# Spreading per-token norm factors over the partitions on TensorE, with new instruction orders, in a transformer block with conditioned norms

**Profiler page.** One profiled execution on the slowest core, in us unless ns is written; L12 is line 12 of the kernel. 1 busy time (PEld: TensorE's weight loads), 2 busy tenths in 40 slices (PEclk: granted clock), 3 DMA queues, 4 the chain that ended last, 5 costly groups with the idle time before them and its releaser, 6 DMA issues.

```text
span 1063.4 us, 24070 instructions
## 1 busy us (share of the span) xinstructions
PE 935.2 (88%) x8988; PEld 797.0 (75%) x8988; DVE 668.0 (63%) x1082; ACT 555.2 (52%) x1255; POOL 458.6 (43%) x394
## 2 busy tenths in 40 slices
PE   5668898979979799797998989989898998979898
PEld 4457686868868588686877878878687886868787
DVE  3737586574865648566575866657476575757743
ACT  4536455544555456454565555556455555644542
POOL 4345335353443434434353443535344353532533
PEclk9769998998989999898999999999899999989999
DMA  4210011011100001101011110101011011100000
GB/s 172 81 30 21 31 38 34 2 40 30 39 30 16 25 28 39 30 20 30 20 40 30 39 30 20 30 20 40 30 39 30 1 39 30 40 10 1 21 21 20
DMA packets 31354, 34.05 MB, mean 32 GB/s; under 512 B 9056, under 2 KB 26656, under 8 KB 31200
## 3 DMA queue, kind: packets, MB, share of 16 engines
q1 hardware_dynamic: 31104, 33.59, 10.2%
q10 hardware_dynamic: 224, 0.10, 0.0%
HBM read 25.27 MB, written 8.42 MB: 32 GB/s over the span
## 4 chain that ended last, share of the span: by engine, by line
PE 68%; issue 14%; ACT 6%; POOL 5%; DVE 3%; DMA 2%; ACTq 1%; POOLq 0%; DVEq 0%; SPq 0%
PE ps L1080 6%; PE ps L1219 6%; PE ps L1081 6%; PE ps L1082 6%; PE ps L1220 5%; PE ps L1225 5%; PE ps L1235 4%; PE ps L1238 4%; PE ps L1236 4%; PE ps L1191 4%; PE ps L1108 3%; PE ps L1181 3%; PE ps L1206 3%; PE ps L1109 3%; PE ps L1111 3%
## 5 line engine op out<-in xcount | busy, mean ns | idle before, releaser
L285 POOL TENSOR_TENSOR h_lo<-h,h_hi 128x512 fp32r<-128x512 f32 x128 | 164.0, 1286 | 165.6 <-ACT h_hi L512 161.7
L291 POOL TENSOR_TENSOR probs<-probs,recip 128x512 f32<-128x512 f32 x128 | 140.2, 1095 | 214.3 <-DVE recip L823 157.8
L834 DVE SCALAR_TENSOR_TENSOR shared<-shared,ps 128x512 f32<-128x512 f32 x128 | 87.6, 685 | 161.0 <-ACT shared L507 159.9
L1080 PE MATMUL ps<-out_w_hi,h_hi 128*128 128x256 f32 x512 | 149.8, 293 | 6.2 <-issue 5.6
L1081 PE MATMUL ps<-out_w_lo,h_hi 128*128 128x256 f32 x512 | 148.1, 289 | 3.2 <-issue 3.2
L1082 PE MATMUL ps<-out_w_hi,h_lo 128*128 128x256 f32 x512 | 147.4, 288 | 0.0
L512 ACT CAST h_hi<-h 128x512 fp32r<-128x512 f32 x128 | 79.1, 618 | 92.9 <-DVE h L841 92.0
L507 ACT ACTIVATE shared<-ps 128x512 f32<-128x512 f32 x128 | 76.4, 597 | 94.5 <-PE ps L1225 91.7
L1219 PE MATMUL ps<-xn_hi,gate_w_hi 128*128 128x512 f32 x256 | 116.2, 454 | 2.6 <-DVE shared L834 1.2
L1220 PE MATMUL ps<-xn_hi,gate_w_lo 128*128 128x512 f32 x256 | 106.4, 416 | 5.0 <-issue 5.0
L1081 PEld LDWEIGHTS ps<-out_w_lo,h_hi 128*128 128x128 f32 x512 | 100.7, 197 | 11.1 <-issue 9.2
(11 more groups left out here) (92 smaller groups left out, 2048.9 us busy)
## 6 DMA issues: line engine op xcount, KB each, us to landing
x_in<-in_x SPq DMA_DIRECT2D x16, 512.0 KB, 3.4
xT_in<-in_xT SPq DMA_DIRECT2D x16, 512.0 KB, 3.3
out<-result SPq DMA_DIRECT2D x15, 512.0 KB, 3.0
inv_all<-inv_rows SPq DMA_DIRECT2D x15, 256.0 KB, 5.0
shared<-in_attT SPq DMA_DIRECT2D x1, 1024.0 KB, 7.6
shared<-in_gateT SPq DMA_DIRECT2D x1, 1024.0 KB, 9.5
shared<-in_hidT SPq DMA_DIRECT2D x1, 1024.0 KB, 4.9
shared<-in_outT SPq DMA_DIRECT2D x1, 1024.0 KB, 5.7
```

What stands on the lines that cost most here:

```text
L285: nc.gpsimd.tensor_tensor(h_lo[:, j % KEPT, :], h[:, j % 2, :], h_hi[:, j % KEPT, :].bitcast(F32), ALU.subtract).then_inc(h_lo_done, 1)
L291: nc.gpsimd.tensor_tensor(own, own, recip[:, p % TOGETHER, :].unsqueeze(2).to_broadcast([P, SEQS, L]), ALU.mult).then_inc(divided, 1)
L834: nc.vector.scalar_tensor_tensor(act_g[:, :], act_g[:, :], 1.0, ps[:, GATE, :], ALU.add, ALU.mult).then_inc(silu_done, 1)
L1080: nc.tensor.matmul(dst, a_hi, b_hi, start=first, stop=False, skip_group_check=skip)
```

**Starting point.**

| what | before |
|---|---|
| median of 3 runs | 1056.92 us (1055.09 to 1058.74) |
| profiled execution, its own time / its span | 1065.48 / 1063.4 us |
| TensorE matmul busy | 935.2 us, 88% |
| VectorE / ScalarE / GpSimd busy | 668.0 / 555.2 / 458.6 us |
| mean granted TensorE clock | 0.947 |
| chain that ended last | PE 68%, issue 14%, ACT 6%, POOL 5% |

**Reference program.**

```python
def _tc_rmsnorm(x, t, gw, gb, bw, bb):
    g = (t @ gw.T + gb)[:, None, :]
    b = (t @ bw.T + bb)[:, None, :]
    inv_rms = jax.lax.rsqrt(jnp.mean(x * x, axis=-1, keepdims=True) + EPS)
    return g * x * inv_rms + b
...
x1 = x + _attention(_tc_rmsnorm(x, t, g1w, g1b, b1w, b1b), Wq, Wk, Wv, Wo)   # 16 heads of 16
y = x1 + _swiglu(_tc_rmsnorm(x1, t, g2w, g2b, b2w, b2b), gate_w, hid_w, out_w)
return x + y      # x is (128, 64, 256), hidden width 1024, all float32
```

**Change tried.** The store and the load of the factors are removed. TensorE spreads the factors of every tile, from tile 2 on into the bank HIDDEN of the feed-forward, between `hidden(u, 4)` and the attention's first value product, which now waits for `scale_rows`. `row_maxima` waits for the `shift` of the pair four before. The orders of all four engines are changed.

```diff
-                    sp.wait_ge(inv1_done, t + 2)
-                    sp.dma_start(inv1_rows.rearrange("k p -> p k"), inv1[:, :],
-                                 allow_slow_non_contiguous=True).then_inc(inv1_out, 16)
-                    sp.wait_ge(inv1_out, 16 * t + 16)
-                    sp.dma_start(inv1_all[:, :], inv1_rows.rearrange("k p -> (k p)").unsqueeze(0).to_broadcast([P, TOK])
-                                 ).then_inc(inv1_in, 16)
...
+        def spread_bank(u):
+            if isinstance(u, int) and u <= 1:
+                return PAIR + 3 * u
+            return HIDDEN
...
             def scale_rows(u):
 
                 dve.wait_ge(xT_loaded, 16 * u + 16)
-                if alone(u):
-                    dve.wait_ge(inv1_mm, 1)
-                    factors = ps[:, PAIR, :]
-                else:
-                    dve.wait_ge(inv1_in, 16 * u)
-                    factors = inv1_all[:, :]
+                dve.wait_ge(inv1_mm, u + 1)
+                factors = ps[:, spread_bank(u), :]
...
             def row_maxima(t, p):
                 dve.wait_ge(score_mm, ROUNDS * t + p // TOGETHER + 1)
+                wait(dve, shift_done, PAIRS * t + p - TOGETHER + 1)
...
-            def spread_factors():
-
-                pe.wait_ge(inv1_done, 1)
+            def spread_factors(u):
+
+                pe.wait_ge(inv1_done, u + 1)
+                if not alone(u):
+                    wait(pe, h_done, CHUNKS * (u - 2) + 5 if not isinstance(u, int) or u > 1 else 0)
+                if isinstance(u, int) and u == 1:
+                    pe.wait_ge(probsT_done, TOGETHER)
                 for k in range(BLK):
-                    last = nc.tensor.transpose(ps[:, PAIR, k * P:(k + 1) * P],
+                    last = nc.tensor.transpose(ps[:, spread_bank(u), k * P:(k + 1) * P],
                                                inv1[:, k:k + 1].to_broadcast([P, P]), ident)
                 last.then_inc(inv1_mm, 1)
...
                     else:
                         pe.wait_ge(h_done, CHUNKS * (t - 1) + 5)
+                        if ahead:
+                            pe.wait_ge(scaled1, t + 2)
```

The order of TensorE in a tile of the loop:

```diff
                 hid(u, 1)
-                down(u, 0)
+                transpose_probs(t, 0)
                 gate(u, 2)
                 hid(u, 2)
-                transpose_probs(t, 0)
-                transpose_probs(t, 1)
+                down(u, 0)
                 gate(u, 3)
                 hid(u, 3)
+                down(u, 1)
+                gate(u, 4)
+                hid(u, 4)
+                transpose_probs(t, 1)
                 transpose_probs(t, 2)
                 transpose_probs(t, 3)
-                gate(u, 4)
-                hid(u, 4)
+                spread_factors(t + 1)
+                gate(u, 5)
                 scores(t, 1)
                 values_probs(t, 0)
-                gate(u, 5)
-                down(u, 1)
                 down(u, 2)
+                gate(u, 6)
                 down(u, 3)
+                hid(u, 5)
                 down(u, 4)
-                hid(u, 5)
                 transpose_probs(t, 4)
                 transpose_probs(t, 5)
-                transpose_probs(t, 6)
-                gate(u, 6)
                 hid(u, 6)
                 project_q(t + 1, 0)
+                gate(u, 7)
+                transpose_probs(t, 6)
                 transpose_probs(t, 7)
                 project_k(t + 1, 0)
+                project_q(t + 1, 1)
                 values_probs(t, 1)
-                project_q(t + 1, 1)
-                gate(u, 7)
+                project_k(t + 1, 1)
                 project_out(t, ahead)
                 hid(u, 7)
-                project_k(t + 1, 1)
+                project_v(t + 1, 1)
                 down(u, 5)
-                project_v(t + 1, 1)
+                down(u, 6)
                 transpose_norm2(t, 0)
                 transpose_norm2(t, 1)
                 project_v(t + 1, 0)
-                down(u, 6)
                 down(u, 7)
```

More of the change, by code:

```diff
@@ L138, in conditioned_block @@
         x_loaded, xT_loaded, x_res_done, stored = sem("x_loaded"), sem("xT_loaded"), sem("x_res_done"), sem("stored")
-        inv1_out, inv1_in, inv1_mm = sem("inv1_out"), sem("inv1_in"), sem("inv1_mm")
+        inv1_mm = sem("inv1_mm")
         ms1_done, mse1_done, inv1_done, scaled1 = map(sem, ["ms1_done", "mse1_done", "inv1_done", "scaled1"])
@@ L292, in divide @@
                                         ALU.mult).then_inc(divided, 1)
-            inverse_rms(0, ms1, ms1_done, mse1, mse1_done, inv1, inv1_done, scaled1, 0)
+            inverse_rms(0, ms1, ms1_done, mse1, mse1_done, inv1, inv1_done, inv1_mm, 0)
             def low_weights(n, lo, hi, piece):
@@ L318, in next_inverse @@
             def next_inverse(t):
-                inverse_rms(t + 1, ms1, ms1_done, mse1, mse1_done, inv1, inv1_done, inv1_out, 16 * t)
+                inverse_rms(t + 1, ms1, ms1_done, mse1, mse1_done, inv1, inv1_done, inv1_mm, t + 1)
             def inverse2(t):
@@ L332, in first_tile @@
                 u = t - 1
+                low_hid_weights()
                 divide(t, 0)
@@ L336, in first_tile @@
                 divide(t, 3)
+                divide(t, 4)
                 next_inverse(t)
-                divide(t, 4)
                 divide(t, 5)
@@ L341, in first_tile @@
                 divide(t, 7)
-                low_hid_weights()
                 low_norm1(t + 1, 0)
@@ L351, in steady_tile @@
                 sum_of_inputs(u)
+                divide(t, 0)
                 low_hidden(u, 0)
-                divide(t, 0)
+                low_hidden(u, 1)
                 divide(t, 1)
-                low_hidden(u, 1)
+                low_hidden(u, 2)
                 divide(t, 2)
@@ L358, in steady_tile @@
                 next_inverse(t)
-                low_hidden(u, 2)
                 low_hidden(u, 3)
+                low_hidden(u, 4)
+                low_norm1(t + 1, 0)
                 divide(t, 4)
-                low_hidden(u, 4)
                 divide(t, 5)
+                low_norm1(t + 1, 1)
                 divide(t, 6)
-                low_norm1(t + 1, 0)
-                low_norm1(t + 1, 1)
                 divide(t, 7)
@@ L378, in last_tile @@
                 divide(t, 1)
+                low_hidden(u, 1)
                 divide(t, 2)
                 divide(t, 3)
-                low_hidden(u, 1)
+                low_hidden(u, 2)
                 sum_of_inputs(u)
-                low_hidden(u, 2)
                 divide(t, 4)
+                low_hidden(u, 3)
                 divide(t, 5)
-                low_hidden(u, 3)
-                low_hidden(u, 4)
                 divide(t, 6)
                 divide(t, 7)
+                low_hidden(u, 4)
                 low_hidden(u, 5)
+                low_hidden(u, 6)
                 inverse2(t)
-                low_hidden(u, 6)
                 low_hidden(u, 7)
@@ L398, in after_last @@
                 low_hidden(u, 0)
+                sum_of_inputs(u)
                 low_hidden(u, 1)
                 low_hidden(u, 2)
-                sum_of_inputs(u)
                 low_hidden(u, 3)
@@ L564, in first_tile @@
                 u = t - 1
+                high_hid_weights()
                 exp(t, 0)
@@ L572, in first_tile @@
                 keep_transposed(t, 1)
+                exp(t, 4)
+                keep_transposed(t, 2)
                 squares1(t + 1)
-                keep_transposed(t, 2)
-                exp(t, 4)
                 keep_transposed(t, 3)
                 exp(t, 5)
-                high_hid_weights()
                 exp(t, 6)
@@ L581, in first_tile @@
                 keep_transposed(t, 4)
+                exp(t, 7)
+                second_norm1(t + 1)
                 keep_transposed(t, 5)
-                exp(t, 7)
+                high_norm1(t + 1, 0)
+                keep_transposed(t, 6)
+                high_norm1(t + 1, 1)
+                keep_transposed(t, 7)
                 high_out_weights()
[L585 to L588, removed]
                 high_attention(t, 1)
-                high_norm1(t + 1, 1)
+                first_queries(t + 1)
                 first_keys(t + 1)
-                first_queries(t + 1)
                 squares2(t)
@@ L603, in steady_tile @@
                 exp(t, 0)
+                tanh(u, 1)
                 high_hidden(u, 0)
-                tanh(u, 1)
                 exp(t, 1)
                 keep_input(t)
+                tanh(u, 2)
+                keep_transposed(t, 0)
                 exp(t, 2)
                 high_hidden(u, 1)
-                tanh(u, 2)
+                high_hidden(u, 2)
+                tanh(u, 3)
                 exp(t, 3)
-                keep_transposed(t, 0)
+                squares1(t + 1)
+                tanh(u, 4)
                 keep_transposed(t, 1)
-                tanh(u, 3)
-                squares1(t + 1)
-                high_hidden(u, 2)
                 keep_transposed(t, 2)
```

(188 more changed lines are left out.)

2 lines of the change are left out of this document (removed).

**Effect.** Faster: a run takes 7.4% less time than it did.

The kernel after takes 978.02 us (median of 4 runs, 977.82 to 980.2) against 1056.37 us before (4 runs, 1055.09 to 1058.74): 0.9261 of the time, 95% interval 0.9239 to 0.9282. It is 78 us faster. The profiled execution took 977.82 us.

What follows compares the result with a forecast made beforehand. TensorE, busy 88% of the span, was taken as the bound. Gains of 60, 21 and 5 us less 7 for transposes make 79 at best; less 7 of returning waits, 72 off 1056.9: 985 us, range 958 to 1018.

Steps and rivals of the forecast that it cites:

- TensorE's instruction stream held up behind the store: In each tile, TensorE's unexplained idle time was read as its instructions being delayed by the slow store of the factors.
- The strongest way to the other side: Stops belong to the loop's code and stay; transposes and a new stall are added: about 1074 us; chance of slower 0.04.
- Stops: TensorE's unexplained idle time, 45.3 us before the probability-value matmuls, about 60 us with smaller groups, goes with the store.
- Clock: Matmuls after a stop pass at 0.41 instead of 0.28 us; estimated loss 1.5 us per tile, 21 us over 14 tiles.
- First tile: The 7.7 us wait for the next tile's normed input shrinks by perhaps 5 us, without the round trip.
- Transposes: Four added per tile in place of store and load cost 0.44 us, 7 us over 15 tiles.
- The wait of the value products for the scaling: New wait of the value matmuls in each tile; a gate chunk and the scores between should hide most of it.
- Returning waits: Some idle time comes back as waits on division or casts, about half a microsecond per tile, 7 us in all.
- The new orders may also win a little: The changed engine orders might give a small extra gain; no size was stated.

**Why the prediction was right.**

**The main cause.** The kernel before stored 512 factors of 4 bytes in each tile as 512 separate pieces. While that store ran, over 8 us, TensorE stopped amid runs of matmuls that wait for nothing, 60.1 us in the whole span, and went on at about the moment at which the store had landed and the load that waits for it was issued: within 0.6 us of it in 11 of the 13 tiles that show a stop. With the old orders and the whole round trip through DRAM kept, and only the pieces made 16 bytes (128 of them), the kernel took 975.96 us, 0.9151 of before; the change itself came to 978.02 us, 0.9261 (979.4 us and 0.9189 where the kernel before takes 1064.9 us; it takes 1066.4 us beside the run with 16-byte pieces). With the 4-byte store put back into the changed kernel, for nobody to read, it took 1020.2 us. So the gain is that of no longer storing in 4-byte pieces; it needs neither the transposes nor the new orders nor the end of the round trip.

**What the stop is.** The prediction took it for TensorE's instruction stream held up behind the store. The runs fit this but don't show it: the stops begin anywhere within a group of matmuls that has one wait at its head, and vanish with the store or with larger pieces; while TensorE stood still from 559.6 to 562.7 us, VectorE and GpSimd began new instructions (at 560.34 and 561.62 us). Which resource is shared, no run shows. The Trainium skill, page "Runtime: NRT & Kernel Launch", section "Instruction fetch mechanics", says that each engine's sequencer fetches its instructions in blocks through a DMA queue of its own while it executes, at a cost "mostly hidden". The traces agree where no 4-byte store runs (with the store left out, no stop in any tile); whether the 60.1 us beside it are fetches that weren't hidden stays open.

**The strongest way to the other side** was that the stops belong to the loop's code and stay. The old loop without the store has none, and 972.9 us. The Trainium skill, in the same page and section, says that a taken branch can force a fetch before execution goes on; here every kernel takes the branch of its loop, and with the 4-byte store gone no such stop is left inside it.

**The sum, term by term.** Forecast: 60 us of stops, 21 of clock, 5 in the first tile, less 7 for the transposes and 7 of returning waits, 72 in all, 985 us. Measured: 78 us, 978.0 us, inside 958 to 1018. That the sum came within 7 us is in part luck, as misses of either sign offset each other. Between the profiled spans, 87.4 us apart as the profiled execution of the kernel before took 1065.48 us, the stops make 59.5, TensorE's busy time 23.9, the waits for divided probabilities 10.9 and the first tile's wait for its normed input 7.7, less 19.8 us of new waits for the values: 82 us.

- Stops: 60.1 us to 0.6 us. Right.
- Clock: between the old orders with and without the store TensorE's busy time for the same 8988 matmuls falls from 935.2 to 910.0 us, 25 us where 21 were estimated (mean granted clock 0.947 and 0.980).
- First tile: 11.3 us and not 5. With the store left out but the old orders kept, tile 1's scores start only 2 us earlier (83.35 against 85.33), so 9 of the 11 came with the new orders and the transposes in place of the load, which no run separates; 5.0 us of the 7.7 us wait for the next tile's normed input had stayed. This term was too small.
- Transposes: four more of them made a tile of the changed kernel 58.0 us where its shorter tiles take 57.5, as the 0.44 us said. Right per tile. The wait of the value products for the scaling stayed hidden, as forecast: in the changed kernel they wait 2.8 us in all, for transposed probabilities and `h`.
- Returning waits: the reason given was that the stops had let the other engines catch up. That step failed. In the old orders without the store the waits for division fell, from 17.3 to 7.6 us (to 6.4 in the changed kernel), a gain that stood in no term, and the scores' wait for the values is 15.5 us as before (15.4). Only the waits of the gate products for VectorE's `shared` rose, from 1.2 to 5.5 us. What returned in the changed kernel, 19.8 us, came from the new order: with one down projection in place of two behind the last value projection, each tile opens with 2.3 us of waiting instead of 0.9, and a down projection takes the 1.4 us between them (12 matmuls, one each 0.12 us). Its longer tiles, 58.9 us in place of 57.5 in each second or third, also show a dip of the clock behind that wait where windows were read (0.68 from 250 to 254 us).
- "The new orders may also win a little": in the first tile perhaps, in a steady tile no. From the scores of tile 1 to those of tile 15 the changed kernel takes 813.9 us, the old orders without the store 799.4 us (83.35 to 882.76): 14.5 us lost, some 6 of them transposes by their 0.44 us, against 9.3 us won before tile 1.

Open: how long a stop is. The same store cost about 40 us in the new orders and some 90 in the old, and about 26 in the old orders when the broadcast load was issued ahead of it and waited for nothing. In the new orders the stops ranged from none to 6.8 us, in the old from none recorded to 7.3 (4.9, 0.7 and 1.7 in one tile). That it hangs on where in its instructions TensorE is when the store starts is a guess that wasn't tried, and it can't be all: the 90 and the 26 us were measured with the same order of instructions.

**What to carry to other kernels.**

Look for idle time "issue" of TensorE within a group of matmuls that waits only at its head, and lay the transfers of the same microseconds beside it: if it ends when a store of many small pieces lands, the pieces may be the price, though the transfer is off the critical path and only 2 KB long. Try the layout first: one dimension order changed (128 pieces of 16 bytes for 512 of 4) brought as much as the whole change. (That run used the factors of other tokens; a load that brings them in the right order from this layout wasn't tried.) And set a new order of the engines against the old with the other part of the change in both: here the order hid a loss of some microseconds behind a gain of 78.

**What the runs showed of the hardware.**

- A store of 2 KB from SBUF to DRAM in 512 pieces of 4 bytes let the transfer that waited for it go after 8.5 to 11.2 us, in 128 pieces of 16 bytes after 1.4 to 2.8 us. The Trainium skill, page "DMA: Bandwidth & Descriptors", section "Why small descriptors are slow (HBM only)", gives each packet a fixed overhead; the two times agree in direction.
- Beside such a store TensorE, which has nothing to do with it, stopped for up to 7.3 us in a tile, and the granted clock fell behind the stop: 0.75 over the stretch of 559.5 to 566.2 us before, at whose end matmuls passed at 0.41 and, from 566.2 us on, again at 0.28 us.
- More work took little more time: twice the transposes took 980.88 us, where the changed kernel took 978.02 and 979.4 us on two chips, in place of 6.6 us more; all but one of the tiles of 58.9 us stayed away, and the mean granted clock was 0.987 against 0.979.
